# Fewer input loads, buffers cleared first, a new order of the instructions and new filling matmuls in an eight-core transformer kernel

### Which function is being tuned?

```python
x = x + tanh(g_xattn[0]) * L0_xattn(layernorm(x), ctx, ctx)   # 16 heads, scores of l2-normed q and k, squared, no softmax
x = x + tanh(g_ffn[0])   * L0_ffn(layernorm(x))               # fp4 quantised activations and weights, silu gate, width 352
x = x + tanh(g_xattn[1]) * L1_xattn(layernorm(x), ctx, ctx)   # one head, masked softmax
x = x + tanh(g_ffn[1])   * L1_ffn(x)                          # 16 heads with softmax, norm, 8 experts (top 2), norm
```

### Which lines change?

1. The array `small` (bias columns and gates, 27 columns) becomes the last columns of the load `consts`; one load fewer, and ScalarE's stages that waited for `small` wait for `consts`.
2. The load `rows` is cut in two: its first two rows (`bo0`, `bv1`) go earlier, the rest stays where it was.
3. GpSimd clears all its buffers (`cleared.0` to `.2`) as its first stages.
4. The normalising stage `normal` (x1, x4) uses `scalar_tensor_tensor` with `rstd` broadcast along the row, in place of `tensor_scalar` with two scalars.
5. `ORDER` is new on every engine, found by a search over durations with noise; `IDLE` is new.

```diff
-        const = sb("const", [C_END])
+        const = sb("const", [C_END + S_END])
...
-                sp.dma_start(small[:], small_in).then_inc(ld_small, 16)
                 sp.dma_start(const[:], consts).then_inc(ld_const, 16)
                 sp.dma_start(w0T[:, WV0:WO0 + 1], w0b).then_inc(ld_w0b, 16)
                 sp.dma_start(par[:], par_in).then_inc(ld_par, 16)
                 sp.dma_start(wraw[:], ffn).then_inc(ld_ffn, 16)
+                sp.dma_start(rows[:, 0:2 * P], wide(rows_in[0:2 * P])).then_inc(ld_bo, 16)
                 sp.dma_start(wdir[:], wdir_in).then_inc(ld_dir, 16)
                 sp.dma_start(msk[:].rearrange("p g t s -> p (g t) s"), m_v).then_inc(ld_m, 16)
-                sp.dma_start(rows[:], wide(rows_in)).then_inc(ld_rows, 16)
+                sp.dma_start(rows[:, 2 * P:R_END], wide(rows_in[2 * P:R_END])).then_inc(ld_rows, 16)
...
-                    act.wait_ge(ld_small, 16)
-                    copy(g, tg[:], small[:, S_GATE:S_END], ACT.Tanh)
+                    act.wait_ge(ld_const, 16)
+                    copy(g, tg[:], const[:, C_END + S_GATE:C_END + S_END], ACT.Tanh)
...
-                            last = ve.tensor_scalar(dst[:, g, t, :], source(g, t), mv[:, i - 1, g, t, 0:1],
-                                                    rstd[:, i - 1, g, t:t + 1], ALU.subtract, ALU.mult)
+                            last = ve.scalar_tensor_tensor(out=dst[:, g, t, :], in0=source(g, t),
+                                                           scalar=mv[:, i - 1, g, t, 0:1],
+                                                           in1=rstd[:, i - 1, g, t:t + 1].to_broadcast([P, P]),
+                                                           op0=ALU.subtract, op1=ALU.mult)
...
     "TensorE": """
-        a_k.0:0 a_xT.0:0 a_q.0:0 a_ssk.0:0 a_v.0:0 a_k.0:1 a_ssq.0:0 a_s.0:0 a_s.1:0 a_sh.0:0 a_sh.1:0
-        a_v.0:1 a_xT.0:1 a_av.0:0 a_rqT.0:0 c_k.0:0 a_q.0:1 a_av.1:0 c_v.0:0 a_r.0:0 a_o.0:0 a_ssq.0:1
+        a_k.0:0 a_xT.0:0 a_ssk.0:0 a_q.0:0 a_v.0:0 a_k.0:1 a_ssq.0:0 a_s.0:0 a_sh.0:0 a_s.1:0 a_v.0:1
+        a_sh.1:0 a_rqT.0:0 a_xT.0:1 a_av.0:0 a_av.1:0 c_k.0:0 a_q.0:1 a_r.0:0 a_o.0:0 c_v.0:0 c_m.0:0
...
     "VectorE": """
-        n1.0:0 n1.1:0 n1.2:0 x1.0:0 a_q.0:0 a_q.1:0 n1.0:1 n1.1:1 a_rk.0:0 a_vb.0:0 n1.2:1 a_rq.0:0
-        w_q.0:2 w_q.1:2 w_q.2:2 w_q.3:2 a_rk.1:0 a_vz.0:0 a_rq.1:0 a_vz.1:0 x1.0:1 w_q.4:2 w_q.5:2
+        n1.0:0 n1.1:0 n1.2:0 x1.0:0 a_rk.0:0 a_rk.1:0 n1.0:1 n1.1:1 n1.2:1 a_q.0:0 a_vb.0:0 a_q.1:0
+        w_q.0:2 w_q.1:2 a_rq.0:0 w_q.2:2 w_q.3:2 a_rq.1:0 a_vz.0:0 a_vz.1:0 x1.0:1 a_o.0:0 w_q.4:2
...
     "GpSimd": """
-        r1.0:0 cleared.0:2 r1.0:1 cleared.1:2 w_q.0:2 mask.0:0 scaled.0:2 a_xb.0:0 mask.0:1 w_q.1:2
-        r2.0:0 r2.1:0 mask.1:0 cleared.2:2 mask.1:1 scaled.4:2 c_f.0:0 a_xb.0:1 scaled.3:2 scaled.1:2
+        cleared.0:2 cleared.1:2 cleared.2:2 r1.0:0 r1.0:1 w_q.0:2 scaled.0:2 a_xb.0:0 a_xb.0:1 w_q.1:2
+        r2.0:0 mask.0:0 r2.1:0 mask.0:1 mask.1:0 c_f.0:0 mask.1:1 scaled.1:2 r2.0:1 c_f.1:0 r2.1:1
...
 IDLE = """
     a_k.0:0 17 0.0
-    a_q.0:0 4 0.1
-    a_xT.0:1 19 1.0
+    a_xT.0:0 12 0.0
+    a_s.0:0 4 0.0
+    a_sh.0:0 2 0.3
+    a_s.1:0 12 0.3
+    a_rqT.0:0 3 1.0
+    a_xT.0:1 3 1.0
...
-    s_xT.0:0 19 0.0
+    f_r.1:1 16 0.0
+    s_xT.0:0 3 0.0
...
```

More of the change, by code:

```diff
@@ L76, in places, with flamingo_gated_stack @@
     return found
-def flamingo_gated_stack(nc, x, ctxT, mask, consts, w0, w0b, small_in, par_in, rows_in, ffn, wdir_in, gw, b2, w1, w2, out):
+def flamingo_gated_stack(nc, x, ctxT, mask, consts, w0, w0b, par_in, rows_in, ffn, wdir_in, gw, b2, w1, w2, out):
     x_v, m_v, o_v = (ap.rearrange("(t p) d -> p t d", p=P) for ap in (x, mask, out))
@@ L96, in flamingo_gated_stack @@
         tri = const[:, C_TRI:C_END].rearrange("p (a b) -> p a b", a=E)
-        w0T = sb("w0T", [4, P]); small = sb("small", [S_END]); rows = sb("rows", [R_END])
-        col = small[:, 0:N_COL]
+        w0T = sb("w0T", [4, P]); rows = sb("rows", [R_END])
+        col = const[:, C_END:C_END + N_COL]
         par = sb("par", [S])
@@ L168, in flamingo_gated_stack @@
         ld_c = [signal("ld_ctx%d" % g) for g in range(G)]; ld_x = [signal("ld_x%d" % g) for g in range(G)]
-        ld_const = signal("ld_const"); ld_w0 = signal("ld_w0"); ld_w0b = signal("ld_w0b"); ld_par = signal("ld_par"); ld_small = signal("ld_small"); ld_rows = signal("ld_rows")
+        ld_const = signal("ld_const"); ld_w0 = signal("ld_w0"); ld_w0b = signal("ld_w0b"); ld_par = signal("ld_par"); ld_bo = signal("ld_bo"); ld_rows = signal("ld_rows")
         ld_ffn = signal("ld_ffn"); ld_m = signal("ld_mask"); ld_dir = signal("ld_dir")
@@ L262, in scaled @@
                     if k == 0:
+                        pl.wait_ge(ld_bo, 16)
+                        after(pl, "ScalarE", "gates", WEIGHTS)
+                    if k in (2, 4):
                         pl.wait_ge(ld_rows, 16)
-                        after(pl, "ScalarE", "gates", WEIGHTS)
                     if k == 4:
@@ L1324 @@
     "TensorE": """
-        a_k.0:0 a_xT.0:0 a_q.0:0 a_ssk.0:0 a_v.0:0 a_k.0:1 a_ssq.0:0 a_s.0:0 a_s.1:0 a_sh.0:0 a_sh.1:0
-        a_v.0:1 a_xT.0:1 a_av.0:0 a_rqT.0:0 c_k.0:0 a_q.0:1 a_av.1:0 c_v.0:0 a_r.0:0 a_o.0:0 a_ssq.0:1
-        w_t.0:2 w_t.1:2 w_t.2:2 f_xT.0:0 c_m.0:0 a_s.1:1 a_ssk.0:1 f_xT.1:0 f_gu.0:0 f_gu.1:0 a_sh.1:1
-        a_s.0:1 a_sh.0:1 c_k.0:1 f_r.1:0 a_rqT.0:1 a_av.0:1 a_av.1:1 a_r.0:1 f_r.0:0 a_o.0:1 f_hT.0:0
-        c_m.0:1 c_v.0:1 f_dn.0:0 f_hT.1:0 f_dn.1:0 f_xT.0:1 c_xT.0:0 f_xT.1:1 c_s.0:0 f_gu.0:1 f_gu.1:1
@@ L1330 @@
[L1330 to L1338, removed]
-    "ScalarE": """
[L1340 to L1352, removed]
@@ L1353 @@
-    "VectorE": """
-        n1.0:0 n1.1:0 n1.2:0 x1.0:0 a_q.0:0 a_q.1:0 n1.0:1 n1.1:1 a_rk.0:0 a_vb.0:0 n1.2:1 a_rq.0:0
-        w_q.0:2 w_q.1:2 w_q.2:2 w_q.3:2 a_rk.1:0 a_vz.0:0 a_rq.1:0 a_vz.1:0 x1.0:1 w_q.4:2 w_q.5:2
[L1356 to L1367, removed]
-        x5.3:0 s_k.0:1 s_k.1:1 g_l.0:0 g_l.1:0 g_p.0:0 g_p.1:0 g_p.2:0 g_r.0:0 g_r.1:0 g_r.2:0 g_r.3:0
[L1369 to L1375, removed]
@@ new lines @@
+        a_k.0:0 a_xT.0:0 a_ssk.0:0 a_q.0:0 a_v.0:0 a_k.0:1 a_ssq.0:0 a_s.0:0 a_sh.0:0 a_s.1:0 a_v.0:1
+        a_sh.1:0 a_rqT.0:0 a_xT.0:1 a_av.0:0 a_av.1:0 c_k.0:0 a_q.0:1 a_r.0:0 a_o.0:0 c_v.0:0 c_m.0:0
+        a_ssq.0:1 w_t.0:2 w_t.1:2 w_t.2:2 f_xT.0:0 a_s.1:1 a_sh.1:1 a_ssk.0:1 f_xT.1:0 f_gu.0:0 f_gu.1:0
+        c_k.0:1 a_s.0:1 a_sh.0:1 c_v.0:1 a_r.0:1 a_rqT.0:1 a_av.0:1 a_av.1:1 f_r.0:0 a_o.0:1 f_hT.0:0
+        c_m.0:1 f_dn.0:0 f_hT.1:0 f_r.1:0 f_dn.1:0 c_xT.0:0 f_xT.0:1 c_s.0:0 f_xT.1:1 f_gu.0:1 f_gu.1:1
@@ new lines @@
+        c_pT.0:0 c_av.0:0 f_r.1:1 s_xT.0:0 f_r.0:1 s_k.0:0 s_v.0:0 s_q.0:0 f_hT.0:1 s_s.0:0 s_sh.0:0
+        f_dn.0:1 f_hT.1:1 s_s.1:0 s_sh.1:0 f_dn.1:1 c_xT.0:1 c_s.0:1 s_t.0:0 s_t.1:0 c_pT.0:1 c_av.0:1
+        s_av.0:0 s_rT.0:0 s_av.1:0 s_b.0:0 s_o.0:0 s_xT.0:1 s_v.0:1 s_k.0:1 e_xT.0:0 s_q.0:1 g_b.0:0
+        g_l.0:0 e_h.0:0 e_h.1:0 e_h.3:0 s_s.1:1 s_s.0:1 s_sh.1:1 s_sh.0:1 e_h.2:0 g_t.0:0 e_h.4:0
+        e_h.5:0 e_y.0:0 e_y.1:0 e_h.6:0 e_h.9:0 e_h.7:0 e_h.8:0 s_t.1:1 s_t.0:1 e_y.2:0 e_b.0:0 s_av.0:1
@@ new lines @@
+        s_av.1:1 s_rT.0:1 e_h.11:0 s_b.0:1 e_h.10:0 s_o.0:1 e_y.3:0 e_y.4:0 e_h.12:0 e_h.14:0 e_xT.0:1
+        e_h.13:0 g_b.0:1 g_l.0:1 e_h.2:1 e_h.1:1 e_h.3:1 e_h.0:1 e_y.5:0 e_h.15:0 e_h.7:1 e_h.6:1
+        e_y.1:1 g_t.0:1 e_h.5:1 e_h.4:1 e_y.0:1 e_y.6:0 e_y.7:0 e_y.2:1 e_b.0:1 e_h.8:1 e_h.10:1 e_h.9:1
+        e_h.11:1 e_y.3:1 e_y.4:1 e_h.12:1 e_h.13:1 e_h.15:1 e_h.14:1 e_y.5:1 e_y.6:1 e_y.7:1""",
+    "ScalarE": """
+        a_k.0:0 gates.0:2 a_k.1:0 ready.1:2 a_xT.0:0 ready.0:2 a_q.0:0 a_q.3:0 a_q.1:0 a_q.2:0 a_s.0:0
+        ready.3:2 a_rqx.0:0 a_s.1:0 a_rqT.0:0 w_q.0:2 a_xT.0:1 a_k.0:1 c_k.0:0 a_q.0:1 ready.2:2 a_k.1:1
+        ready.4:2 a_q.3:1 f_z.0:0 f_z.1:0 a_q.1:1 c_m.1:0 a_q.2:1 f_qx0.0:0 w_t.0:2 c_v.0:0 w_t.1:2
+        f_qx1.0:0 f_r.0:0 w_t.2:2 c_m.0:0 f_xT.0:0 a_s.1:1 f_xT.1:0 f_gu.0:0 f_gu.1:0 a_rqx.0:1 c_k.0:1
+        a_s.0:1 f_qh0.0:0 a_rqT.0:1 c_v.0:1 f_qh1.0:0 f_hT.0:0 f_z.0:1 f_z.1:1 f_r.0:1 c_m.1:1 f_x.0:0
+        f_hT.1:0 f_qx0.0:1 f_qx1.0:1 f_x.1:0 c_m.0:1 c_xT.0:0 f_xT.0:1 f_xT.1:1 f_gu.0:1 c_e.0:0 c_e.1:0
+        c_pT.0:0 f_gu.1:1 f_qh0.0:1 s_xT.0:0 s_k.0:0 f_qh1.0:1 s_k.1:0 s_q.0:0 s_v.0:0 s_v.1:0 f_hT.0:1
+        f_x.0:1 f_hT.1:1 f_x.1:1 c_xT.0:1 s_e.0:0 s_e.1:0 c_e.0:1 c_e.1:1 s_t.0:0 c_pT.0:1 s_t.1:0
+        s_rx.0:0 s_rT.0:0 s_xT.0:1 s_k.0:1 e_xT.0:0 s_k.1:1 s_q.0:1 s_v.0:1 s_v.1:1 g_e.0:0 e_h.0:0
+        e_h.1:0 g_t.0:0 e_h.2:0 e_h.3:0 e_h.4:0 e_h.5:0 s_e.1:1 s_e.0:1 s_t.1:1 s_t.0:1 e_h.6:0 s_rx.0:1
+        e_h.7:0 s_rT.0:1 e_h.8:0 e_h.9:0 e_h.10:0 e_h.11:0 e_xT.0:1 e_h.12:0 e_h.13:0 g_e.0:1 e_h.2:1
+        e_h.3:1 e_h.15:0 e_h.0:1 e_h.14:0 e_h.1:1 g_t.0:1 e_h.4:1 e_h.6:1 e_h.5:1 e_h.7:1 e_h.8:1
+        e_h.9:1 e_h.10:1 e_h.11:1 e_h.12:1 e_h.13:1 e_h.14:1 e_h.15:1""",
@@ new lines @@
+    "VectorE": """
```

(72 more changed lines are left out.)

### Where does the old version spend its time?

How to read it: one execution, slowest core, us unless ns; L and a number is a source line. 1 busy time by engine, 2 the same in 40 slices (tenths; PEclk the granted TensorE clock), 3 DMA queues, 4 the chain that set the end, 5 groups by cost and what they waited for, 6 DMA issues and landing times.

```text
span 120.0 us, 3001 instructions; the slowest of 8 cores (117.4 to 120.0 us)
## 1 busy us (share of the span) xinstructions
PE 107.2 (89%) x1127; PEld 83.8 (70%) x1127; DVE 86.5 (72%) x266; ACT 60.7 (51%) x153; POOL 33.6 (28%) x52
## 2 busy tenths in 40 slices
PE   6759999995999999996998999999999999999930
PEld 4447977784766886474665775759999988989830
DVE  0335598668789996889999988589974647275882
ACT  1525076529859277412925951835873634605500
POOL 1130268648360062315503237300000200001211
PEclk9975555999999999999999999999999999999999
DMA  1699795000000000000000000000000000000101
GB/s 50 157 297 334 192 307 210 25 0 0 5 0 5 5 0 0 0 0 0 5 0 0 0 11 0 0 5 0 0 0 0 5 0 0 0 5 3 31 16 44
DMA packets 3551, 5.14 MB, mean 43 GB/s; under 512 B 1224, under 2 KB 2896, under 8 KB 3280
## 3 DMA queue, kind: packets, MB, share of 16 engines
q1 hardware_dynamic: 2832, 4.42, 12.2%
q10 hardware_dynamic: 704, 0.52, 1.7%
...
## 4 chain that ended last, share of the span: by engine, by line
PE 40%; issue 28%; POOL 15%; DVE 11%; ACT 3%; POOLq 1%; DVEq 0%
PE ps L908 36%; POOL rstd L250 4%; PE ps L915 2%; POOL wraw L234 2%; ACT PT L341 2%; PE ps L1197 1%; DVE src L593 1%; POOL bkf L309 1%; DVE wraw L647 1%; DVE wraw L649 1%; DVE wax L636 1%; POOL mv L242 1%; POOL keep L299 1%; DVE xn L593 1%; POOL hT L314 1%
## 5 line engine op out<-in xcount | busy, mean ns | idle before, releaser
L908 PE MATMUL ps<-zeros 128*128 128x256 bf16 x112 | 19.4, 317 | 1.1 <-POOL zeros L219 1.1
L341 ACT ACTIVATE PT<-ps,small 128x256 f32<-128x256 f32 x32 | 13.3, 467 | 11.1 <-PE ps L908 11.1
L908 PE MATMUL ps<-w_s,PT 128*128 128x128 f32 x128 | 16.5, 277 | 0.0
L908 PE MATMUL ps<-xmT,w_s 128*128 128x256 f32 x64 | 16.4, 384 | 0.0
L908 PEld LDWEIGHTS ps<-w_s,PT 128*128 128x128 f32 x128 | 15.8, 192 | 0.7 <-issue 0.2
L250 POOL TENSOR_TENSOR rstd<-mv,mhalf 128x2 f32<-128x2 f32 x10 | 7.4, 739 | 30.8 <-DVE mv L585 30.3
L908 PEld LDWEIGHTS ps<-zeros 128*128 128x128 bf16 x112 | 12.4, 115 | 4.5 <-POOL zeros L219 1.1
L908 PEld LDWEIGHTS ps<-xmT,w_s 128*128 128x128 f32 x64 | 11.1, 190 | 1.4 <-issue 0.4
L858 DVE SCALAR_TENSOR_TENSOR acc<-ps,wgt,acc 128x128 f32<-128x128 f32 x28 | 8.7, 343 | 2.8 <-PE ps L908 2.6
L257 POOL TENSOR_TENSOR rstd<-mv,mhalf 128x1 f32<-128x1 f32 x4 | 2.3, 572 | 21.2 <-DVE mv L878 21.2
L341 ACT ACTIVATE A<-ps 128x1024 f32<-128x1024 f32 x4 | 4.1, 1024 | 4.4 <-PE ps L908 4.4
...
## 6 DMA issues: line engine op xcount, KB each, us to landing
...
wraw<-in_ffn SPq DMA_DIRECT2D x1, 560.0 KB, 8.2
...
```

The lines of the kernel that those rows point to most:

```text
L341: act.activation(dst, source, f, **kw).then_inc(done["ScalarE"][g], 1)
L908: return pe.matmul(o, l, r, start=start, stop=stop)
```

### How fast was the old version?

| | |
|---|---|
| measured time, median of 3 | 122.39 us |
| time of the profiled execution | 121.8 us |
| its span, slowest core (core 5) | 120.0 us |
| spans of all cores | 117.4 to 120.0 us |
| busy: TensorE, its weight load | 107.2 us (89%), 83.8 us (70%) |
| busy: VectorE, ScalarE, GpSimd | 86.5 us (72%), 60.7 us (51%), 33.6 us (28%) |
| of TensorE's busy time, matmuls over zeros | 19.4 us, 112 of them |

### Faster or slower?

The edit cost 4.8% of the run time.

The changed kernel took 128.67 us, median of 4 (128.31 to 131.98), against 122.41 us (122.26 to 122.64): ratio 1.048, 95% interval 1.045 to 1.051, so 6.3 us slower. Little of this lies in the experts: from the first expert matmul to the end of the span it was 42.6 to 42.7 us on the eight cores before and is 43.0 to 43.1 now. Core 3, shown first, is the extreme of its eight; the table further down gives the range over all of them.

A forecast was written before the change was run, and what follows sets the result against it. TensorE bounds the experts from about 76 us, so gains lie ahead: the first two terms, side by side, about 1.5 us, VectorE passing on perhaps 1.1, plus 0.5 for normalising: 122.4 - 1.6 = 120.8 us, range 118.8 to 122.8.

The forecast's parts named there:

- The weights: Ahead of the FFN: VectorE's stage waiting for TensorE moves behind the weights, so their quantising ends up to 1.7 us earlier.
- TensorE's start: Ahead of the first transposes: twelve matmuls over zeros keep the clock up partway, so attention 0 ends 1 to 2 us earlier.
- The clock as the way to a slower end: Rival: 3 filling matmuls, formerly 19; half clock through both groups' first attention into the FFN, about 123.5 us; chance slower 0.14.
- The normalising form: Normalising steps: 0.28 us a tile saves 0.4 us just ahead of the experts, some in group 0's earlier ones; 0.5 counted.
- The bias columns: First key copy: bias columns land later with the constants, some 0.5 us, hidden behind the norm of x.
- The experts: From about 76 us: TensorE runs them with hardly a gap at full clock, and the diff leaves that work unchanged.

### Why was the prediction wrong?

The kernel was forecast at 120.8 us and took 128.67, against 122.41 before.

**The main cause.** The new order put the fp4 rounding of the feed-forward weights behind attention 0's last stages, on two engines: ScalarE takes the weights' magnitudes after the copies that wait for TensorE's second scores and transposed norms, and VectorE rounds after the product that ends the attention, for which it idled 1.95 to 6.04 us over the cores (before at most 1.06). On every core of the kernel before it was 9.6 us from the first reduce of the weights to GpSimd's second product, in the changed kernel 10.9 to 15.0. This pushes the weight transposes and group 0's gate and up products, on which everything after hangs (88.1 us follow them on every core whose clock stayed full in them), and TensorE's idle gap ahead of the second transposes is 1.68 us on seven of the eight cores, where it was 0.94 to 1.24. On two cores of the profiled execution the clock was then at half, 1.2 GHz, in those very products; on three it was at half for about 3 us and back before them, on two more with the same gap it stayed full. Two cores alike up to 28.2 us ended at 119.4 and 124.0 us. Moving the weights' rounding alone ahead on both engines, with the changed kernel's filling and loads kept and the two engines' moves not tried apart, gave 123.58 us (median of ten; ratio to the kernel before 1.005, 0.998 to 1.013): by the medians 5.1 of the 6.3 us.

**The weights, forecast up to 1.7 us earlier.** This step failed, and it turned the sign: they were ready later. It was read off the head of VectorE's order: the stage that had waited for TensorE stood ahead of the weights' first reduce and was moved behind it. But the reduce did not start earlier (10.4 to 13.5 us over the cores, before 10.7 to 13.7), since VectorE's new order has two other waits ahead of it: the norm of group 1's x, which idled up to 3.63 us for the second load of x, and the norms of group 0's keys, which idled 1.1 to 4.2 us for a product of TensorE. And the chain of the weights goes through ScalarE and GpSimd; the places of its later steps, in ScalarE's order and further down VectorE's, were not read.

**TensorE's start, forecast 1 to 2 us earlier with a higher clock.** Half of this came. With twelve filling matmuls in the gap the records show full clock on every core up to 10 us, and the first 16 score products took 0.67 to 0.69 us on seven of eight cores, where the 64 of the kernel before had run at half clock (3.20 us in place of 1.85) on five. But the start itself was not earlier: over the eight cores the first query product began at 7.28 to 10.41 us, before at 7.67 to 8.76. The load of the first attention weights landed 3.2 to 5.3 us after its issue, before 3.1 to 3.8, so the first key product began up to 1.5 us later than on any core before (4.56 to 6.63 us against 4.64 to 5.12), and the twelve filling matmuls stand between that product and the transposes of x. On two cores they took 2.4 and 2.7 us, against 1.5 on the others, and the transposes of x began 3.2 and 1.7 us after the norm was ready. With the new loads and form but the order and filling of before, that load was late too (3.2 to 4.9 us), and the kernel took 121.9 us: there it cost nothing. What it costs under the new order is open, as no run has the new order with the old loads. On the slowest core, where the start was early (7.43 us), the gain was lost again: VectorE's masks of q, on which the scores wait, stood behind the norm that waited for x, TensorE idled for 3.5 us, and the clock was at half from about 14 to 24 us. With that norm moved behind the masks alone the kernel took 126.26 us, 2.4 us less.

**The clock as the way to a slower end.** The forecast's rival was that 19 filling matmuls had become 3 and the half clock would last into the feed-forward block, at 123.5 us. The place was right, the reason only in part and the price too low. The half clock was in that block on some cores, after a gap that the late weights had widened. With 18 more filling matmuls ahead of the block the kernel took 124.98 us, 3.7 us less; with the filling of the kernel before in the new order it took 131.58, 2.9 us more. The forecast took the half clock for a thing of the first 21 us, as one core's page showed it. On another core of the same execution of the kernel before the clock was full or nearly so up to 18 us: where it falls differs by core, and the time is that of the slowest.

**The normalising form, forecast at 0.5 us.** Mis-sized. Group 0's first pair of tiles went from 1.00 to 0.62 us, but the pair that was said to save 0.4 us just ahead of the experts went from 0.99 to 1.07 us: one of its tiles took 804 ns in the new form, where it had taken 737 ns. The 0.28 us taken as its price were of another stage with other operands. With all of the change but order and filling, the kernel took 121.9 us, ratio 0.997 (0.994 to 1.0005).

**The bias columns, forecast to delay the first key copy by 0.5 us, hidden behind the norm of x.** The size was missed, and the cause was another. The copy began at 5.3 to 7.5 us over the cores, before at 5.3 to 6.1, and it waited for TensorE's key product, whose weights landed late as said above.

**The experts, forecast unchanged.** Nearly: from the first expert matmul to the end it was 42.6 to 42.7 us and is 43.0 to 43.1. The whole part after the start of the gate and up products is 88.1 us where it was 87.0. With the order and filling of before but the new loads and form it was 87.5; which move costs the other 0.6 us was not tried.

Open: with the weights' rounding moved ahead, ten executions lay between 120.34 and 126.44 us, the kernel before between 120.62 and 122.80 us in thirteen beside them. Only the fastest was profiled, with full clock in the clock rows of all its cores. Of the slower ones only spans and mean clocks are known, and they point two ways: in one the slowest core had 123.5 us at a mean clock of 0.933, in another 124.7 us at 0.989. What the slower ones lose, and with it the last 1.4 us of the medians, is not shown.
